# First attention of a two-layer kernel: two places for the shared keys, column groups for every product, another order in two slots

### Which function is being tuned?

```python
nq = _rms(x @ w_cq, g_qnorm)                 # latent of the queries, 96 wide
q = concat(nq @ w_dq_nope, rope(nq @ w_dq_rope))       # 32 + 64 per head
ckv = _rms(x @ w_ckv, g_kvnorm)              # latent of the keys, 32 wide
k1 = concat(ckv @ w_dk_nope, rope(x @ w_krope) / N_HEAD)   # rope part shared by all heads
ks, vs = keys and values of 32 selected rows
kw, vw = keys and values of all rows (x @ w_wink, roped; x @ w_winv)
a1, a3 = attn(q, k1, v1, causal), attn(q, kw, vw, causal)
a2 = attn(q, ks, vs)
out = (g0 * a1 + g1 * a2 + g2 * a3) @ w_proj
```

### What was edited?

`kk` gets a second place for the shared keys, and the batches take the two in turn, so L940 waits only for the last scores of the turn before. `sq` shares its memory with `nq`. The parameter `wide` of `task` goes: each product task but the transposes runs in column groups in every slot. In slot 6 `krot_1` stands ahead of `trq`, in slot 18 `qrot_2` ahead of `p2_23`; ScalarE evacuates `trq` after the exponentials of its slot, not ahead of them.

```diff
-    1: ["s2_01"], 2: ["krot_0"], 3: ["tok"], 4: ["s2t_0"], 6: ["trq", "krot_1"], 7: ["s2_23"], 8: ["kn_01", "v_00"],
+    1: ["s2_01"], 2: ["krot_0"], 3: ["tok"], 4: ["s2t_0"], 6: ["krot_1", "trq"], 7: ["s2_23"], 8: ["kn_01", "v_00"],
...
-    16: ["qn_1"], 17: ["kn_23", "krot_2"], 18: ["p2_23", "qrot_2"], 19: ["qn_2"], 20: ["krot_3"], 21: ["qn_3"],
+    16: ["qn_1"], 17: ["kn_23", "krot_2"], 18: ["qrot_2", "p2_23"], 19: ["qn_2"], 20: ["krot_3"], 21: ["qn_3"],
...
-        sq = ph.sb("sq", [128, 2, QL])
...
+        sq = nq
...
-        kk = ph.sb("kk", [128, 1 + 16, T])
-        k1 = kk[:, 0, :]
-        kT = kk[0:D0, 1:17, :].rearrange("p (j g) t -> p j g t", j=4)
+        kk = ph.sb("kk", [128, 2 + 16, T])
+        kT = kk[0:D0, 2:18, :].rearrange("p (j g) t -> p j g t", j=4)
...
                     if n == "trk":
                         bank = misc(n, t, dve)
-                        if t.attends:
-                            dve.wait_ge(scores_full, t.unit(UNITS - 1))
-                        nc.vector.tensor_scalar(k1, bank[:, 0:T], g["kv_scale"][:], None, ALU.mult).then_inc(k1_ready, 1)
+                        if t.follows:
+                            dve.wait_ge(scores_full, t.unit(-1))
+                        nc.vector.tensor_scalar(kk[:, t.pb % 2, :], bank[:, 0:T], g["kv_scale"][:], None, ALU.mult).then_inc(k1_ready, 1)
...
                     for s in range(SLOTS):
-                        if "trq" in t.tasks(s):
-                            task("trq", t)
...
                         for n in t.tasks(s):
-                            if n != "trq":
-                                task(n, t)
+                            task(n, t)
...
-                            last = wide(bank[:, 192 * i:192 * i + 192], xT[:, 128 * i:128 * i + 128], w_tok[:])
+                            last = groups(bank[:, 192 * i:192 * i + 192], xT[:, 128 * i:128 * i + 128], w_tok[:])
...
-                            last = wide(bank[:, T * half:T * half + T], w_q[:, 1 + half, int(n[-1]), :], nqT[:])
+                            last = groups(bank[:, T * half:T * half + T], w_q[:, 1 + half, int(n[-1]), :], nqT[:])
...
-                                last = wide(bank[:, C * i:C * i + C], oT[:, k, 128 * i:128 * i + 128], w_out[:, k, :], k == 0, k == 3)
+                                last = groups(bank[:, C * i:C * i + C], oT[:, k, 128 * i:128 * i + 128], w_out[:, k, :], k == 0, k == 3)
...
-                            head = 1 + 4 * j + k
-                            last = mm(bank[32 * j:32 * j + 32, 0:2 * keys_of(i)], qT[:, j, k, 32 * i:32 * i + 32], kk[:, 0:head + 1:head, 0:keys_of(i)])
+                            head, shared = 2 + 4 * j + k, t.b % 2
+                            last = mm(bank[32 * j:32 * j + 32, 0:2 * keys_of(i)], qT[:, j, k, 32 * i:32 * i + 32], kk[:, shared:head + 1:head - shared, 0:keys_of(i)])
...
                         for n in t.tasks(s):
-                            task(n, t, mm if s % 2 == 0 else groups)
+                            task(n, t)
```

More of the change, by code:

```diff
@@ L849, in body @@
                             pool.wait_ge(rs_ready, 1)
-                            nc.gpsimd.memset(kk[D0:128, 1:17, :], 0.0).then_inc(kk_zero, 1)
+                            nc.gpsimd.memset(kk[D0:128, 2:18, :], 0.0).then_inc(kk_zero, 1)
                             pool.wait_ge(kk_zero, 1)
@@ L1167, in groups, with task @@
                     return last
-                def task(n, t, wide):
+                def task(n, t):
                     bank = psM[:, t.bank(n), :]
@@ L1189, in task @@
                         for half in range(2):
-                            last = wide(bank[:, T * half:T * half + T], w_q[:, 1 + half, int(n[-1]), :], nqT[:])
+                            last = groups(bank[:, T * half:T * half + T], w_q[:, 1 + half, int(n[-1]), :], nqT[:])
                     if n[:2] == "qn":
                         for i, part in enumerate((0, 3)):
-                            last = wide(bank[:, T * i:T * i + T], w_q[:, part, int(n[-1]), :], nqT[:])
+                            last = groups(bank[:, T * i:T * i + T], w_q[:, part, int(n[-1]), :], nqT[:])
                     if n[:4] == "krot":
                         for half in range(2):
-                            last = wide(bank[:, T * half:T * half + T], w_k[:, 1 + half, int(n[-1]), :], xT)
+                            last = groups(bank[:, T * half:T * half + T], w_k[:, 1 + half, int(n[-1]), :], xT)
                     if n[:2] == "kn":
                         for i in range(2):
-                            last = wide(bank[:, T * i:T * i + T], w_k[:, 0, int(n[-2]) + i, :], xT)
+                            last = groups(bank[:, T * i:T * i + T], w_k[:, 0, int(n[-2]) + i, :], xT)
                     if n[:2] == "v_":
                         a, i = int(n[2]), int(n[3])
-                        last = wide(bank, xTv[:, 128 * i:128 * i + 128], w_val[:, a, :])
+                        last = groups(bank, xTv[:, 128 * i:128 * i + 128], w_val[:, a, :])
                     if n in ("s2_01", "s2_23"):
@@ L1248, in scores @@
                             for j in range(4):
-                                head = 1 + 4 * j + k
+                                head, shared = 2 + 4 * j + k, t.b % 2
                                 last = mm(bank[32 * j:32 * j + 32, 256 * n:256 * n + 2 * keys_of(i)], qT[:, j, k, 32 * i:32 * i + 32],
-                                          kk[:, 0:head + 1:head, 0:keys_of(i)], n == 0, n == 1)
+                                          kk[:, shared:head + 1:head - shared, 0:keys_of(i)], n == 0, n == 1)
                     last.then_inc(scores_full, 1)
```

### What does the profiler show before the change?

How to read it: one execution, slowest core, us unless ns; L and a number is a source line. 1 busy time by engine, 2 the same in 40 slices (tenths; PEclk the granted TensorE clock), 3 DMA queues, 4 the chain that set the end, 5 groups by cost and what they waited for, 6 DMA issues and landing times. The chain is left out here.

```text
span 1625.6 us, 46173 instructions
## 1 busy us (share of the span) xinstructions
PE 1515.6 (93%) x16268; PEld 988.7 (61%) x16268; DVE 1167.3 (72%) x5053; ACT 1015.1 (62%) x3690; POOL 753.4 (46%) x949
## 2 busy tenths in 40 slices
PE   6799999999999999999999999785799997899997
PEld 4356666666666666666666666554577775566664
DVE  6477777787787787787787787636478775566666
ACT  2277787777777777778778778423677773233331
POOL 3555556555555555555555554204466773100001
PEclk9799999999999999999999999868699999999998
DMA  5442233223223223223223224463000000000000
GB/s 177 130 98 71 55 73 74 58 69 76 61 70 75 61 67 75 63 69 74 62 70 76 60 68 126 162 245 97 1 3 2 2 2 1 7 7 7 14 7 14
DMA packets 77911, 102.89 MB, mean 63 GB/s; under 512 B 27082, under 2 KB 35827, under 8 KB 77171
## 3 DMA queue, kind: packets, MB, share of 16 engines
q1 hardware_dynamic: 77298, 99.42, 22.5%
q10 hardware_dynamic: 384, 0.52, 0.1%
HBM read 34.34 MB, written 6.82 MB: 25 GB/s over the span
## 5 line engine op out<-in xcount | busy, mean ns | idle before, releaser
L1128 ACT ACTIVATE at_p<-at_p,at_nm 128x256 f32<-128x256 f32 (+7 forms) x1024 | 414.6, 409 | 165.6 <-DVE at_nm L1012 162.8
L867 POOL TENSOR_TENSOR at_p<-at_p,at_rz 128x512 f32<-128x512 f32 (+4 forms) x384 | 331.5, 864 | 305.8 <-DVE at_rz L1019 305.7
L1012 DVE CUSTOM_DVE_ANT_0 at_p<-at_psS,at_e_mask 128x256 f32<-128x256 f32 (+7 forms) x1024 | 262.2, 303 | 108.5 <-PE at_psS L1162 107.7
L1162 PE MATMUL at_psS<-at_kk,at_qT 128*32 128x512 f32 (+7 forms) x4096 | 316.0, 409 | 11.2 <-DVE at_kk L940 10.5
L887 POOL TENSOR_TENSOR main_spare<-at_rc,at_rsn 128x512 f32<-128x512 f32 x128 | 163.8, 1280 | 91.5 <-DVE at_rsn L932 91.4
L1261 PEld LDWEIGHTS at_psT<-main_ident,at_p 128*128 128x128 f32 x1536 | 176.4, 140 | 44.6 <-issue 32.9
L1261 PE MATMUL at_psT<-main_ident,at_p 128*128 128x128 f32 x1536 | 200.8, 273 | 1.8 <-POOL at_p L867 1.6
L1128 ACT ACTIVATION_READ_ACCUMULATOR at_p<-at_p,at_nm 128x1 f32 x1024 | 195.8, 191 | 0.0
L2383 ACT ACTIVATE moe_s<-moe_ps,moe_e_b 128x512 f32<-128x512 f32 x80 | 55.0, 687 | 165.4 <-PE moe_ps L2543 165.4
L1162 PEld LDWEIGHTS at_psS<-at_kk,at_qT 128*32 128x32 f32 x4096 | 105.5, 109 | 85.4 <-issue 48.7
L2543 PE MATMUL moe_ps<-main_xT_all,moe_e_w 128*128 128x512 f32 x320 | 152.2, 607 | 0.0
(11 more groups left out here) (337 smaller groups left out, 2840.1 us busy)
## 6 DMA issues: line engine op xcount, KB each, us to landing
at_qT<-main_spare SPq DMA_DIRECT2D x504, 64.0 KB, 2.0
at_kk<-main_spare SPq DMA_DIRECT2D x384, 64.0 KB, 2.0
ffn_w<-w SPq DMA_DIRECT2D x10, 1024.0 KB, 12.5
main_spare<-w SPq DMA_DIRECT2D x6, 1024.0 KB, 7.2
ks_dram<-l_pT SPq DMA_DIRECT2D x12, 256.0 KB, 4.1
at_ksb<-ks_dram SPq DMA_DIRECT2D x16, 192.0 KB, 2.7
main_resid<-x SPq DMA_DIRECT2D x8, 256.0 KB, 5.5
main_at_qk<-w_bias SPq DMA_DIRECT2D x1, 2048.0 KB, 13.5
```

Of the source, the lines that this page charges most:

```text
L867: nc.gpsimd.tensor_tensor(pv, pv, rz[:, r, 0:n_].unsqueeze(2).to_broadcast([128, n_, w]), ALU.mult).then_inc(norm_ready, 1)
L1012: nc.vector.tensor_tensor_reduce(p[:, s % P_RING, of_p], psS[:, s % 2, of_bank], mask[:, 256 - w:256], -1.0, FLT_MAX, ALU.add, ALU.min, nm ...
L1128: last = nc.scalar.activation(seg, seg, ACT.Exp, bias=nm[:, r, i:i + 1], scale=-1.0, accum_out=z[:, r, i:i + 1])
L1162: return nc.tensor.matmul(out, lhsT, rhs, start=start, stop=stop, skip_group_check=True)
```

### How long did it take before?

| | before |
|---|---|
| time, median of 3 runs | 1621.16 us (1620.36 to 1624.23) |
| profiled execution: its time, its span | 1627.4 us, 1625.6 us |
| granted TensorE clock, mean | 0.963 |
| busy over the span | TensorE 93%, VectorE 72%, ScalarE 62%, GpSimd 46% |
| the 1,024 maxima (L1012), VectorE | 262.2 us |
| grouped score products (L1162, at_psS), TensorE | 316.0 us, idle before 11.2 us, 10.5 of it for L940 |
| transposes of probabilities (L1261), TensorE | 200.8 us |

### What was predicted before the run?

TensorE was taken to bound the first attention. Savings of 10.5 us (key wait) plus 13.5 us (column groups) made 24 us, nearly all kept: 1598 us predicted, 8 in 10 within 1588 to 1611.

### Faster or slower?

New time over old: 0.9878, so faster.

| | before | after |
|---|---|---|
| time, median of 4 runs | 1622.70 us (1620.36 to 1624.45) | 1603.55 us (1598.17 to 1606.06) |
| ratio, 95% interval | | 0.9878 (0.9849 to 0.9908) |
| profiled execution: its time, its span | 1627.4, 1625.6 us | 1606.06, 1604.3 us |
| granted TensorE clock, mean | 0.963 | 0.955 |
| idle before the score products (at_psS) | 11.2 us | 1.1 us |

The kernel became 19.15 us faster; the prediction said 24 and 1598 us, in a range of 1588 to 1611. The turn is the distance from one `trq`, the transposes of the query latents that stand once in each turn, to the next (515.25 to 575.03 before, 509.18 to 567.40 after). It lost 1.56 us, and 15 turns carry that gain: 23.4 us. So the turns gave nearly the whole sum, and some 4 us were given back elsewhere.

What follows compares the result with a forecast made beforehand.

Steps and rivals of the forecast that it cites:

- The bottleneck: First attention, 200 to 950 us: TensorE sets the pace, busy 740.36 of 750 us; VectorE has 592.14, ScalarE 572.04.
- The wait for the shared keys: Head of each turn: scores idle for VectorE's key copy; a second place removes the whole wait, 10.5 us over 15 turns.
- The column groups: Nine slots a turn: grouped projections behind grouped scores save one of two array switches, 0.10 us each, 13.5 us over 15 turns.
- The order of slots 6 and 18: Reordering two slots serves the same end as column groups, fewer array switches; no separate gain was counted.
- the banks: Shared banks come free in another order, but TensorE shows no wait for one; no cost was counted in the sum.
- The feared way to a slower end: Banks freed by VectorE's rotations hold TensorE twice a turn for 1.4 us, 42 us less the 24: 1639 us; slower 0.05.

### Why was the prediction right in its sum, and which terms missed?

The prediction gave 1598 us (1588 to 1611); 1603.55 us was measured, faster as forecast. The main cause of the gain is the second place for the shared keys: with that part alone the kernel took 1611.47 us against 1624.10, 12.6 us less by the medians and 13.6 by the ratio of 0.9916 (0.9883 to 0.9949). The sum held in part by luck: errors of its terms offset one another.

1. **The bottleneck** (TensorE sets the pace, the other engines have time left): right. After the change TensorE is busy 750.00 of 750 us in mid-phase, and a turn fell from 59.78 to 58.22 us; VectorE has 606.80 and follows.

2. **The wait for the shared keys** (10.5 us in 15 turns, taken whole): right in mechanism, too small in size. The wait is gone: nobody waits for the copy any more. But a turn became 0.88 us shorter with that part alone, 13.2 us in all. The idle time of 0.7 us leaves out the ending and the starting of the pipeline around a wait: before, from the start of the scores ahead of it to those behind it 1.19 us passed, 0.51 more than the 0.68 us idle, where the same scores with work right behind them hold TensorE 0.36 us.

3. **The column groups** (nine tasks save one of two switches, 0.10 us each, 13.5 us): this step failed. With the new order in both kernels, grouping alone made a turn 0.48 us shorter (59.59 to 59.11), 7.2 us in all. The 0.10 us was the difference between 0.96 us of a full-width task with full-width transposes behind it and 0.86 us of a grouped task with grouped scores behind it. The successor differed, and the end of a stretch depends on it: with transposes behind, the grouped task holds TensorE 0.98 us, and the transposes 1.02 instead of 0.97. Grouped scores, full task, full transposes, grouped scores has two changes of shape; so has grouped scores, grouped task, full transposes, grouped scores. The weight loads show both, each starting only with its product. What is left as gain is that a change of shape costs less in front of transposes than in front of a projection: 1.02 us instead of 0.97 there, against 0.97 instead of 0.86 for a full-width projection. A slot with one such task went from 2.81 to 2.76 us.

4. **The order of slots 6 and 18** (only to serve the same end) **and the banks** (TensorE shows no wait for one): missed. The order alone shortened a turn by 0.19 us, 2.9 us in all. In slot 6 a key projection took a bank that VectorE was still reading. That wait stood in the row of the weight loader, 5.2 us in 16 times, not in that of the products. In slot 18 the order gave nothing: it took 3.30 us before, 3.34 with the new order alone, and 3.30 with the whole change.

5. **The first turn** was not in the sum. There the grouped products let TensorE reach a wait for ScalarE earlier, after 11.41 us of query and key products where it had been 13.83: ScalarE, held 5.48 us by issuing eight transfers, read the bank late. TensorE idled 2.90 us, its granted clock then stood at 0.50, and the last products of the turn and the first scores of the next ran at half speed. The earlier arrival was itself mostly the clock's: over these products it stood at 0.50 until 81.3 us before and until 77.3 after, 4.1 us less; at half speed that is worth 2.0 of the 2.4 us by an estimate. In the other kernel with a grouped first turn it rose sooner still, at 73.3 us, and in the three others with full width at 79.8 to 81.6; why is not shown. From the first transposes of query latents (`trq`, one a turn) to the third the changed kernel took 89.68 us, the kernel before 86.74. The second turn had 1.57 us to save, so about 4.5 us went back. With the first turn alone at full width the wait was 0.33 us, the clock stayed at 1.00, that way took 86.90 us, and the kernel 1598.18 us. In all six traces, of the two kernels and four variants, the clock fell there in the two with a grouped first turn (behind 2.90 and 3.15 us of idle time) and in none of the four with full width.

The parts: 15 turns of 1.56 us are 23.4 us, less 4.5 us is 18.9; 19.15 us was measured. In the two traces the way from the first `trq` to the last products of this attention's values (1031.77 before, 1012.54 after) took 961.98 and 942.35 us, 19.6 less. The forecast of 24 us came close to the turns' 23.4 because 2.7 us more from the wait and 2.9 us from the order stood in for most of the 6.3 us that column groups did not bring.

The feared way to a slower end, banks freed late by VectorE's rotations, did not come about in the steady turns: TensorE is never idle there.

The Trainium skill, "TensorE: Matmul & The Clock Gate", What's actually happening, states that an idle array falls to 1.2 GHz by the gate and comes back to 2.4 GHz under load; the fall at 84.1 us, within the 2.90 us of idle time, and the rise at about 94 us agree.

What stays open: column groups with the old order were not run, so 0.48 us is their worth under the new order. And with runs of one kernel up to 15 us apart, the 4.5 us rest on the traces, one for each kernel, more than on the medians.

### What carries over to other kernels?

When start-to-start times are compared, take pairs with the same kind of successor and count the changes of array shape over the whole cycle: making one task like its forerunner may only move the change to its other side. Look for bank waits in the weight loader's rows too, since products that still drain can hide them. A faster stretch in front of a fixed wait lengthens the wait, and the clock may then fall and cost more than the stretch gained.

### What did the hardware show that was not expected?

A wait of 0.68 us cost 0.88 us of a turn. A full-width product right behind a change of shape holds TensorE 0.96 us where the same 1,024 columns hold it 0.86 or 0.87 us without one. And column groups lose nothing in themselves: the output products of 128 columns took 1.74 us in groups (520.96 to 522.70, 64 instructions) against 1.89 us at full width (528.35 to 530.24, 16 instructions), where by an estimate 0.11 us of the 1.89 goes to a change of shape in front that the groups do not have.
